# The matmul of the norms' running sums in the last attention block, issued twice per unit

**Profile.** How to read it: one execution, slowest core, us unless ns; L and a number is a source line. 1 busy time by engine, 2 the same in 40 slices (tenths; PEclk the granted TensorE clock), 3 DMA queues, 4 the chain that set the end, 5 groups by cost and what they waited for, 6 DMA issues and landing times.

```text
span 3520.4 us, 43141 instructions
## 1 busy us (share of the span) xinstructions
PE 2909.0 (83%) x16809; PEld 2145.2 (61%) x16809; DVE 1961.9 (56%) x4355; ACT 1130.0 (32%) x2481; POOL 613.7 (17%) x554
## 2 busy tenths in 40 slices
PE   3898897999997877655999999999745889878893
PEld 2566555444886864524888877888424777556642
DVE  3555434765117873585333346666567777666537
ACT  1333211222102321233333325555213666322224
POOL 2322100000310011021222313323012333100000
PEclk9999899999997778866999999999857999956676
DMA  2000001121203300002111111111002111000000
GB/s 100 24 25 25 30 1 56 64 70 56 77 20 102 113 15 0 0 1 100 42 35 42 35 41 54 50 49 48 5 37 74 55 58 59 34 0 1 1 0 12
DMA packets 36315, 141.73 MB, mean 40 GB/s; under 512 B 5616, under 2 KB 10768, under 8 KB 34448
## 3 DMA queue, kind: packets, MB, share of 16 engines
q1 hardware_dynamic: 36112, 138.98, 12.0%
HBM read 136.83 MB, written 1.05 MB: 39 GB/s over the span
## 4 chain that ended last, share of the span: by engine, by line
PE 71%; DVE 18%; ACT 6%; issue 3%; DMA 1%; POOL 1%; SPq 0%; DVEq 0%; POOLq 0%; ACTq 0%
PE bank L485 55%; PE bank L3464 2%; PE bank L557 1%; PE bank L2689 1%; PE bank L3455 1%; PE bank L495 1%; DVE stats L525 1%; ACT weights L2718 1%; PE bank L874 1%; DVE L_attn_scratch L3579 1%; PE bank L1914 1%; PE bank L1178 1%; DVE L_xattn_parts L3076 1%; PE bank L3700 1%; DMA L_xattn_scratch<-in_keep 1%
## 5 line engine op out<-in xcount | busy, mean ns | idle before, releaser
L485 PE MATMUL bank<-L_ffn_parts 128*128 128x512 f32 (+3 forms) x2304 | 428.7, 343 | 13.7 <-DVE L_ffn_parts L2573 13.7
L485 PE MATMUL bank<-L_xattn_parts 128*128 128x258 f32 (+1 forms) x2304 | 414.2, 334 | 29.8 <-DVE L_xattn_parts L3076 13.7
L485 PEld LDWEIGHTS bank<-L_ffn_parts 128*128 128x128 f32 (+2 forms) x2304 | 349.6, 184 | 92.6 <-DVE L_ffn_parts L2573 13.7
L485 PEld LDWEIGHTS bank<-L_xattn_parts 128*128 128x128 f32 x2304 | 343.1, 193 | 84.8 <-issue 44.2
L2816 POOL TENSOR_SCALAR weights<-weights,L_xattn_scratch 128x257 f32<-128x257 f32 x256 | 235.1, 937 | 482.9 <-DVE L_xattn_scratch L2759 482.9
L485 PE MATMUL bank<-L_ffn_scratch,weights 128*128 128x512 f32 (+2 forms) x548 | 234.3, 587 | 0.0
L485 PE MATMUL bank<-weights,L_xattn_scratch 128*128 128x512 f32 (+2 forms) x420 | 172.5, 557 | 13.9 <-DVE L_xattn_scratch L1066 10.8
L485 PEld LDWEIGHTS bank<-L_ffn_scratch,weights 128*128 128x128 f32 (+1 forms) x548 | 104.2, 200 | 129.7 <-issue 129.3
L2718 ACT ACTIVATE weights<-bank,L_xattn_scratch 128x257 f32<-128x257 f32 x256 | 118.5, 474 | 195.0 <-DVE L_xattn_scratch L2754 195.0
L485 PE MATMUL bank<-L_xattn_scratch 128*128 128x64 f32 (+3 forms) x928 | 160.5, 329 | 23.7 <-ACT L_xattn_scratch L923 17.0
L485 PE MATMUL bank<-L_ffn_more_parts,L_ffn_parts 128*128 128x512 f32 x768 | 175.9, 392 | 0.0
(11 more groups left out here) (488 smaller groups left out, 5462.6 us busy)
## 6 DMA issues: line engine op xcount, KB each, us to landing
L_xattn_scratch<-in_ctx SPq DMA_DIRECT2D x54, 579.0 KB, 3.8
weights<-in_s_eW SPq DMA_DIRECT2D x32, 512.0 KB, 3.8
L_xattn_scratch<-in_ctx_twice SPq DMA_DIRECT2D x22, 579.0 KB, 3.7
weights<-in_s_Wgu SPq DMA_DIRECT2D x16, 688.0 KB, 4.1
XN<-in_s_eW SPq DMA_DIRECT2D x32, 256.0 KB, 2.7
L_xattn_scratch<-in_ctx SPq DMA_DIRECT2D x32, 193.0 KB, 2.4
weights<-in_s_Wgu SPq DMA_DIRECT2D x8, 768.0 KB, 4.4
weights<-in_ctx_twice SPq DMA_DIRECT2D x10, 579.0 KB, 3.8
```

The lines of the kernel that those rows point to most:

```text
L485: done = pe.e.matmul(out, lhsT=l, rhs=r, start=first and i == 0, stop=stop and i == n - 1)
```

**Timings so far.**

| | before |
|---|---|
| median of 3 runs | 3526.28 us (3519.18 to 3533.57) |
| the profiled execution: time | 3521.91 us |
| the profiled execution: span | 3520.4 us |
| mean granted clock of TensorE | 0.868 of full speed |
| TensorE busy, whole span | 2909.0 us (83%) |
| VectorE busy, whole span | 1961.9 us (56%) |
| reciprocal of the norms (L3579) | 16 times, 3358 ns each, starts 3095.6 to 3321.1 us |

**Reference program.**

```python
q, k, v = proj(Wq, bq), proj(Wk, bk), proj(Wv, bv)
qc = q_c.reshape(c_len, h, dh).transpose(1, 0, 2)
cw = jnp.einsum('hcd,bhsd->bhcs', qc, k)
cw = jnp.exp(cw - jnp.max(cw, axis=-1, keepdims=True))
norm = jnp.cumsum(cw, axis=-1)
kv = jnp.concatenate([k, v], axis=-1)
kv_c = jnp.cumsum(cw[..., None] * kv[:, :, None, :, :], axis=3) / norm[..., None]
k_c, v_c = (kv_c[..., :dh], kv_c[..., dh:])
q = q / (jnp.sqrt(jnp.float32(dh)) * jnp.exp(beta)[None, :, None, None])
sw = jax.nn.softmax(jnp.einsum('bhsd,bhcsd->bhsc', q, k_c), axis=-1)
o = jnp.einsum('bhsc,bhcsd->bhsd', sw, v_c)
```

**Change tried.** In `norms` the matmul into bank 2 is issued twice, with the same operands and the same bank; each issue starts the sum afresh, and the semaphore is raised by the second.

```diff
     def norms(u):
         t, k = divmod(u, DC)
         pe.wait_ge(at("act_keys", u), at("inverse_norms", u - 1), at("outputs_turned", 2 * ((u - 4) // DC) + 1))
-        mm(pe, B[2], [(causal, m.cwT[u % 2])]).then_inc(*pe.did("key_sums"))
+        for _ in range(2):
+            done = mm(pe, B[2], [(causal, m.cwT[u % 2])])
+        done.then_inc(*pe.did("key_sums"))
         pe.wait_ge(at("queries_spread", u), at("masked", 2 * (u - 1) + 1))
```

**Estimate beforehand.** Each unit was taken as almost a single chain through TensorE, with the added matmul wholly on it. 7 units x 1.0, 6 x 0.1 and 1 us made roughly 9 us on 3526: 3535 us, range 3521 to 3551 us.

**Effect.** The kernel now needs 0.59% more time.

With two issues the median is 3539.78 us (3534.38 to 3547.86) against 3519.97 us (3514.71 to 3533.57) before, 12 runs each: ratio 1.0059, 95% interval 1.0047 to 1.0071. The kernel is slower by about 20 us.

The account below looks back on a forecast made before the run.

Parts of the forecast that it names:

- slower by over 0.5%: Whole kernel: one of three outcomes, given chance 0.19, beside within 0.5% at 0.74 and faster by over 0.5% at 0.07.
- all of the added matmul lies on the chain: Ahead of VectorE's reciprocal: the second issue adds its whole time, 2.07 us at low clock or about 1.0 us at high.
- the second issue brings a raise of the clock: In the units: the longer dense stretch raises the clock in nearly every unit instead of about half, worth about 1.6 us.
- a unit that was low: Six units without a raise before: each gains 1.6 us and pays 1.0 to 2.0 us, counted as 0.1 us slower.
- a unit that was raised already: Seven units with a raise before: each only pays for the added issue, about 1.0 us.
- the two initial units: The two initial units of the stage: they pay a little, 1 us in the sum.
- The other side: Scores and heads: raise in every unit lasts longer, units come to 14 us, 15 us less, 3511 us; no separate chance.

**Why the prediction was right on the side and short on the size.**

The main cause of the slowdown is that the second issue stands between the transposes and VectorE's reciprocal, on the chain that every unit waits for, and runs there largely at 1.2 GHz. It lengthened the norms' share of that chain by 22.0 us, and the additional raises of the clock that it brings gave back only about a third of this in the later work (7.4 us). The kernel with the same two matmuls, but the second behind the signal that releases the reciprocal (and into another bank), took 0.9975 of the time before, against 1.0059 with both ahead of it.

The time of 3539.78 us lies only 5 us above the forecast of 3535 us, and that is partly luck: the forecast was 9 us on top of 3526.28 us, and in the larger set of runs the kernel before took 3519.97 us. The change itself, 19.8 us, is more than twice the forecast one. The ratio of 1.0059 is on the side of "slower by over 0.5%", which had been given a chance of 0.19, though its interval (1.0047 to 1.0071) reaches below 0.5%.

The pieces of the chain of waits, added up by line from the first to the last reciprocal (15 units, us; scores are 8 small matmuls of 64 columns per unit, heads 8 of 16; the sums fall up to 0.4 us short of the stretches):

| on the chain | before | two issues | second with 32 rows | second behind the signal | three issues |
|---|---|---|---|---|---|
| norms | 26.6 | 48.6 | 54.3 | 34.4 | 60.6 |
| reciprocal and masks | 39.5 | 66.0 | 35.0 | 54.3 | 65.9 |
| products and pairs | 26.9 | 0.0 | 31.5 | 10.9 | 0.0 |
| scores | 43.9 | 38.0 | 48.1 | 36.0 | 44.6 |
| heads | 43.4 | 41.9 | 43.5 | 13.4 | 43.5 |
| transposes, VectorE's and ScalarE's other work, issue | 45.0 | 44.8 | 44.5 | 69.7 | 44.9 |
| sum | 225.3 | 239.3 | 256.9 | 218.7 | 259.5 |

- **That all of the added matmul lies on the chain: right.** The norms' share went from 26.6 to 48.6 us, 22.0 us more, or 1.5 us per unit; the forecast had 1.0 us at the high clock and 2.07 us at the low. The forecast drew the chain through the reciprocal in every unit; before, it ran so in the seven raised units and the two initial ones, and in the six others through products and pairs (26.9 us in all). The norms stand ahead of both. The kernel with the second issue behind the signal shows it from the other side: the mean unit fell from 15.98 to 14.61 us at the same mean clock of 0.69.
- **That the second issue brings a raise of the clock (from 0.50 to 1.00 of full speed) to nearly every unit: right.** 7 raises became 15, and the mean granted clock of the stretch rose from 0.61 to 0.69. It is the full-row matmul that does it: with 32 rows in the second issue, at the same 512 columns, there were 6 raises at a clock of 0.58, the mean unit took 17.15 us instead of 15.98, and the time was 1.0097 of that before; with 128 rows behind the signal there were 14.
- **That a unit that was low pays for the issue, gains 1.6 us by its raise, and so pays 0.1 us in all: right, in the profiled pair.** Unit by unit, from one reciprocal to the next, before and after (us; the forecast was 8.6 us for the 15 units, and "roughly 9" with its rounding):

| units | before | two issues | change | forecast |
|---|---|---|---|---|
| six without a raise before | 95.79 | 95.29 | -0.5 | 6 x 0.1 |
| seven with a raise before | 99.51 | 110.83 | +11.3 | 7 x 1.0 |
| two initial ones | 30.23 | 33.55 | +3.3 | 1 |
| all 15 | 225.53 | 239.67 | +14.1 | 8.6 |

- **That a unit that was raised already pays only about 1.0 us: too little, 1.6 us.** This is the term that was mis-sized most, 4.3 us of the 5.5 us missing in the stretch. The forecast took the added issue at the high clock there. But the raise came, by the clock record, anywhere from 1.3 us ahead of the reciprocal to 0.6 us behind it (before, 0.3 to 0.8 us ahead), so that most of the two issues ran at the low clock, in some units all (3.63 us on the chain). One of the seven units alone went from 14.01 to 17.90 us: its raise lasted 3.4 us and was over before the scores began. The norms' piece of the chain at the end of that unit, before and after:

```profile
3186.24 1.31 PE bank L485 x2
```

```profile
3201.82 3.54 PE bank L485 x4
```

- **That the two initial units pay 1 us together: wrong.** They paid 3.3 us in all. A raise came there too, but of 3.4 us, over before the scores, which stayed at 3.69 us.
- **What the raises gave back over the whole stretch.** Much of each raise was spent on products and pairs. These have slack there: reciprocal and masks took the place of products and pairs on the chain, 26.5 us in and 26.9 us out, which gains nothing. Only scores (5.9 us less) and heads (1.5 us less) gained: 7.4 us over 15 units for 8 more raises, against 22.0 us paid. That leaves 14.6 us, and the stretch grew by 14.1 us.
- **The other side, that the raise lasts through the heads in every unit: it did not.** The heads ran at the low clock in most units (3.35 us; 41.9 us of chain against 43.4). It came true, though not in every unit, when the second issue stood behind the signal: scores 2.00 us and heads 1.91 us in a raised unit, while heads of 3.35 us were still on the chain in four of the 15, and the kernel ended 8 us below the one before (of the heads' 30 us on the chain 25 us turned into other work of VectorE and ScalarE, so that it gained less than that).
- **A third issue** added 1.34 us per unit (17.32 less 15.98). Of the 20.2 us more on the chain 12.0 us are the norms', 6.6 us the scores' and 1.6 us the heads': a raise that begins during the norms is over before the scores are done. As each lasted 6.8 us, what is bought early is taken from the later work.

The Trainium skill, "TensorE: Matmul & The Clock Gate", section "Part 1: The HAM clock gate", says that the clock knows two rates, and that the activity monitor runs freely, without regard to when the kernel's work starts. On the two rates the trace agrees: 1 us stretches show 0.50 and 1.00, with 0.97 or 0.74 only where the change fell inside. With a monitor that runs freely it is consistent, no more: the raise shifted against the reciprocal from unit to unit by some 1.9 us (1.3 ahead to 0.6 behind). Units of 14.67, 15.98 and 17.90 us had the same instructions, but for 0.69 us of transposes in every second one; they differed in where the raise fell and, the last of them, in its length (3.4 us instead of 6.8).

What stays open: the medians are 19.8 us apart, with an interval of about 17 to 25 us, while the stage in the profiled pair accounts for 14.6 us. In that pair another 9.8 us arose ahead of the stage, in work that the change does not touch. Whether part of the remaining 5 us belongs to the change was not settled. The profiled execution of two issues is also not a middle one: the 12 times fall into seven of 3534.38 to 3540.54 us, with a mean granted clock of 0.873 to 0.876, and five of 3546.57 to 3547.86 us, with 0.871 or 0.872, and it is one of the five (3546.76 us). The readings by unit are of one execution of each kernel. That the place of the second issue decides whether the kernel gets slower or faster rests on the medians. For the three other kernels the same reading (from the last matmul group ahead of the units to the last heads matmul, against 281.5 us before) agrees with the medians: 36.1 us and 36.4 us with three issues, 33.7 us and 33.4 us with 32 rows, 8.4 us and 8.3 us less with the second issue behind the signal.

**What to carry to other kernels.**

Added matmuls can raise TensorE's clock, but what they cost and what they bring depend on their place: behind the signal that releases the next engine, in time that TensorE would spend waiting, they were hidden and the kernel gained 0.25%; in front of it they cost 0.59%. Count a raised clock only for the work that is on the chain while the raise lasts, not for the unit as a whole: here it gave nothing while VectorE's reciprocal and masks (4.5 us) were what was waited for. Work that runs just ahead of the raise is paid at the low clock even in a unit that has one: the raised units paid 1.6 us for the added issue, not 1.0. And look where the raise ends, since moving it earlier moved its end earlier too.

**What the runs showed of the hardware that was not expected.**

- The number of filled rows counts for the clock: a second matmul of 512 columns on 128 rows gave 15 raises and a mean granted clock of 0.69 (14 and 0.69 when it stood behind the signal), one on 32 rows 6 raises and 0.58, where the kernel with no second matmul had 7 and 0.61.
- The raises in the units lasted 6.8 us, or 3.4 us in a few units (three units with both issues ahead of the signal), in all five kernels: with three issues they began up to 2.3 us ahead of the reciprocal and were over sooner by as much.
- Three issues of the 128x512 matmul took 3.61 us in a unit where the clock rose during them, while two took 3.63 us in a unit where it rose after them.
- The times of one kernel spread nearly as wide as the stage grew (14.6 us): 3534.38 to 3547.86 us over 12 runs with two issues, in two groups with a gap of 6 us between them.
